# A graph network and expert layer: one-hot operations placed singly between key comparisons, first products stored unscaled

### Which function is being tuned?

```python
ew = jnp.clip(jnp.abs(_safe(edge_weight)), 1e-06, None)
deg = jax.ops.segment_sum(ew, col, num_segments=N) + 1.0
dis = jax.lax.rsqrt(deg)
for W, b, g, be in ((W1, b1, ln_g1, ln_b1), (W2, b2, ln_g2, ln_b2)):
    h_res = h
    xw = h @ W
    norm = dis[row] * ew * dis[col]
    agg = jax.ops.segment_sum(norm[:, None] * xw[row], col, num_segments=N)
    agg = agg + (dis * dis)[:, None] * xw + b
    h = relu(layernorm(agg, g, be)) + h_res
...
x = x + h                                    # h began as layernorm(x)
x = x + moe_ffn(layernorm(x))                # top 2 of 16 experts
```

### Which lines change?

The three operations of a one-hot group become single steps. From the fifth pair on, two steps follow every comparison, up to the 79th pair; in the first 25 of these pairs the two statistics operations of one tile of `x` stand among them. TensorE's degree products follow pair by pair. As the degrees now come later, the first products are stored without their scale, from s = 84 instead of s = 116, through a bank of their own (taken from the key rows, which keep three), and ScalarE scales the stored tiles in place after `dis` is known. The first tile of the pass waits for the scaled tiles one at a time.

```diff
-KBANKS = 4
+KBANKS = 3
...
-DEG_STEP = 3
-DEG_ROUNDS = -(-len(DEG_COLS) // DEG_STEP)
+HOT_FIRST, HOT_STEP = 4, 2
+HOT_LAST = HOT_FIRST + (3 * len(DEG_COLS) - 1) // HOT_STEP
 LOWS = -(-NT * P // 512)
-LOW_CHUNK = DEG_ROUNDS + 5
-T_DEG, T_VAR, T_APPLY, T_TAB, TAB_STEP = (DEG_ROUNDS + 2) * CH, (DEG_ROUNDS + 6) * CH, (DEG_ROUNDS + 7) * CH, 116, 3
+LOW_CHUNK = 8
+P_PASSED, P_SHIFT, P_DEG = 14, 32, HOT_LAST + 4
+T_VAR, T_APPLY, T_TAB, TAB_STEP, T_DEG, T_SCALE = 60, 66, 84, 3, 2 * P_DEG, 2 * P_DEG + 6
+
+
+def hot_pair(i):
+    return HOT_FIRST + (3 * i + 2) // HOT_STEP
+
+
...
-                def chunk(n):
-                    for s in range(n * CH, (n + 1) * CH):
-                        if s % 2 == 0:
-                            compare(s // 2)
-                        if 0 <= s - T_APPLY - 1 < PAIRS:
-                            guard_h(s - T_APPLY - 1)
-                    if n > 1:
-                        weigh(n - 1)
-
-                def one_hot(i):
+                hi_at = {}
+
+                def one_hot(j):
+                    i, part = divmod(j, 3)
                     c = DEG_COLS[i]
-                    if i >= DRING:
-                        dve.wait_ge(hot_used, i - DRING + 1)
-                    dve.tensor_tensor(hot_hi[:, i % 2, :, :], hi_ref[:, :, :],
-                                      dst_hi[:, c:c + DG].rearrange("p (a g) -> p a g", a=1).to_broadcast([P, NT, DG]),
-                                      ALU.is_equal).then_inc(v, 1)
-                    n[0] += 1
-                    at = n[0]
-                    dve.tensor_tensor(hot[:, i % DRING, :, :], lo_ref,
-                                      dst_lo[:, c:c + DG].rearrange("p (a g) -> p a g", a=1).to_broadcast([P, P, DG]),
-                                      ALU.is_equal)
-                    dve.wait_ge(v, at)
-                    dve.tensor_tensor(hot_w[:, i % DRING, :, :, :],
-                                      hot_hi[:, i % 2, :, :].rearrange("p (a n) g -> p a n g", a=1).to_broadcast([P, 3, NT, DG]),
-                                      w_parts[:, :, c:c + DG].rearrange("p k (a g) -> p k a g", a=1).to_broadcast([P, 3, NT, DG]),
-                                      ALU.mult).then_inc(hot_ready, 1)
-
-                chunk(0)
+                    if part == 0:
+                        dve.tensor_tensor(hot_hi[:, i % 2, :, :], hi_ref[:, :, :],
+                                          dst_hi[:, c:c + DG].rearrange("p (a g) -> p a g", a=1).to_broadcast([P, NT, DG]),
+                                          ALU.is_equal).then_inc(v, 1)
+                        n[0] += 1
+                        hi_at[i] = n[0]
+                    if part == 1:
+                        if i >= DRING:
+                            dve.wait_ge(hot_used, i - DRING + 1)
+                        dve.tensor_tensor(hot[:, i % DRING, :, :], lo_ref,
+                                          dst_lo[:, c:c + DG].rearrange("p (a g) -> p a g", a=1).to_broadcast([P, P, DG]),
+                                          ALU.is_equal)
+                    if part == 2:
+                        dve.wait_ge(v, hi_at[i])
+                        dve.tensor_tensor(hot_w[:, i % DRING, :, :, :],
+                                          hot_hi[:, i % 2, :, :].rearrange("p (a n) g -> p a n g", a=1).to_broadcast([P, 3, NT, DG]),
+                                          w_parts[:, :, c:c + DG].rearrange("p k (a g) -> p k a g", a=1).to_broadcast([P, 3, NT, DG]),
+                                          ALU.mult).then_inc(hot_ready, 1)
+
+                def pair(p):
+                    compare(p)
+                    j = (p - HOT_FIRST) * HOT_STEP
+                    t = p - HOT_FIRST
+                    if 0 <= j < 3 * len(DEG_COLS):
+                        one_hot(j)
+                    if 0 <= t < NT:
+                        if t == 0:
+                            dve.wait_ge(x_in, 32)
+                        if t >= 2:
+                            dve.wait_ge(x_var, t - 1)
+                        dve.bn_stats(stats[:, t % 2, :], xin[:, t, :]).then_inc(x_stats, 1)
+                    if 0 <= j + 1 < 3 * len(DEG_COLS):
+                        one_hot(j + 1)
+                    if 0 <= t < NT:
+                        dve.wait_ge(x_stats, t + 1)
+                        dve.bn_aggr(mv[:, t, :], stats[:, t % 2, :]).then_inc(x_var, 1)
+                    if p % 2 and p > 4:
+                        weigh(p // 2 - 1)
+                    for k in range(2):
+                        if 0 <= 2 * p + k - T_APPLY - 1 < PAIRS:
+                            guard_h(2 * p + k - T_APPLY - 1)
+
+                pair(0)
+                pair(1)
                 link(dve.tensor_copy(work_i[:, :], dst_c))
                 link(dve.tensor_scalar(work_i[:, :], work_i[:, :], 7, None, ALU.logical_shift_right))
                 link(dve.tensor_copy(dst_hi, work_i[:, :]))
                 weigh(0)
                 link(dve.scalar_tensor_tensor(dst_lo, dst_hi, -float(P), dst_c, ALU.mult, ALU.add))
-                chunk(1)
-                at_chunk = 2 + DEG_ROUNDS
-                for c in range(2, CHUNKS):
-                    chunk(c)
-                    for i in range((c - 2) * DEG_STEP, min(len(DEG_COLS), (c - 1) * DEG_STEP)):
-                        one_hot(i)
-                    if c == at_chunk - 1:
+                for p in range(2, PAIRED):
+                    pair(p)
+                    if p == P_PASSED:
+                        for k in range(SC):
+                            ins = dve.tensor_scalar(passed[:, k, :], low[:, 0:NT * P], end_dst[:, k, 1:2], None, ALU.is_gt)
+                        ins.then_inc(passed_ready, 1)
+                    if p % 2 and 0 <= p // 2 - LOW_CHUNK < LOWS:
+                        k = p // 2 - LOW_CHUNK
+                        a = k * BANK
+                        w = min(BANK, NT * P - a)
+                        dve.wait_ge(low_ps, k + 1)
+                        dve.tensor_tensor(low[:, a:a + w], low[:, a:a + w], bank(3, 0, w), ALU.add).then_inc(low_ready, 1)
+                        if k == LOWS - 1:
+                            link(dve.memset(low[:, NT * P:NT * P + 1], 1e6))
...
+                    if p == P_DEG:
                         dve.wait_ge(hot_used, len(DEG_COLS))
                         dve.tensor_reduce(deg[:, :], bank(6, 0, 3 * NT).rearrange("p (c n) -> p n c", c=3), AX_X, ALU.add).then_inc(deg_ready, 1)
                         link(dve.memset(xt, 0.0))
-                    if c == at_chunk:
+                    if p == P_DEG + 2:
                         dve.wait_ge(std_deg, 1)
                         dve.reciprocal(dis[:, :], dis[:, :]).then_inc(dis_ready, 1)
-                        dve.wait_ge(x_in, 32)
-                    for t in range((c - at_chunk) * 7, min(NT, (c - at_chunk + 1) * 7)) if c >= at_chunk else ():
-                        link(dve.bn_stats(stats[:, 0, :], xin[:, t, :]))
-                        ins = dve.bn_aggr(mv[:, t, :], stats[:, 0, :])
-                        if t < NT - 1:
-                            link(ins)
-                        else:
-                            ins.then_inc(var_ready, 1)
-                    if c == at_chunk + 1:
-                        for k in range(SC):
-                            ins = dve.tensor_scalar(passed[:, k, :], low[:, 0:NT * P], end_dst[:, k, 1:2], None, ALU.is_gt)
-                        ins.then_inc(passed_ready, 1)
-                    if 0 <= c - LOW_CHUNK < LOWS:
-                        k = c - LOW_CHUNK
-                        a = k * BANK
-                        w = min(BANK, NT * P - a)
-                        dve.wait_ge(low_ps, k + 1)
-                        dve.tensor_tensor(low[:, a:a + w], low[:, a:a + w], bank(6, 0, w), ALU.add).then_inc(low_ready, 1)
-                        if k == LOWS - 1:
-                            link(dve.memset(low[:, NT * P:NT * P + 1], 1e6))
-                    if c == at_chunk + 4:
-                        dve.wait_ge(std_ready, 1)
-                        link(dve.reciprocal(rstd[:, :], rstd[:, :]))
-                        dve.scalar_tensor_tensor(shift0[:, :], mv[:, :, 0], -1.0, rstd[:, :], ALU.mult, ALU.mult).then_inc(shift_ready, 1)
...
-                    act.activation(tab[q][:, t, :], bank(6, 0, D), ACT.Copy,
-                                   scale=dis[:, t:t + 1]).then_inc(tab_ready[q], 1)
+                    if q == 0:
+                        act.activation(tab[0][:, t, :], bank(3, 0, D), ACT.Copy).then_inc(prod_read, 1)
+                    else:
+                        act.activation(tab[1][:, t, :], bank(6, 0, D), ACT.Copy,
+                                       scale=dis[:, t:t + 1]).then_inc(tab_ready[1], 1)
 
...
+                    if s == T_SCALE:
+                        act.wait_ge(dis_ready, 1)
+                        act.wait_ge(prod_read, NT)
+                        for t in range(NT):
```

(48 more changed lines are left out.)

### What does the profiler show before the change?

The page is one execution under the profiler, slowest core; times in us unless marked ns, Lnnn a source line. Parts: engine busy times, 40 slices in busy tenths (PEclk is TensorE's granted clock), DMA queues, the critical chain, the costliest instruction groups (busy, mean ns, idle before and its releaser), DMA issues. The chain is left out here.

```text
span 1369.1 us, 19411 instructions
## 1 busy us (share of the span) xinstructions
PE 1085.9 (79%) x6336; PEld 930.6 (68%) x6337; DVE 791.4 (58%) x2169; ACT 267.3 (20%) x601; POOL 612.0 (45%) x602
## 2 busy tenths in 40 slices
PE   2888249999999978787999999999507999999400
PEld 1666128888888866676888888888406888888400
DVE  8999989333444432234388888888732333333197
ACT  0000064111111111012112111111203333333110
POOL 3788777777777777720011111111113444444100
PEclk9999999999999998898999999999857999999755
DMA  9996012234333221220453544543593222222363
GB/s 353 404 403 258 1 52 95 67 133 145 106 136 105 89 97 49 97 96 3 151 170 132 176 149 150 179 133 119 180 326 118 66 62 66 62 66 62 115 197 100
DMA packets 82832, 187.08 MB, mean 137 GB/s; under 512 B 29298, under 2 KB 65020, under 8 KB 73020
## 3 DMA queue, kind: packets, MB, share of 16 engines
q1 hardware_dynamic: 46600, 155.75, 31.6%
q0 software_dynamic: 19776, 15.76, 4.5%
q10 hardware_dynamic: 16372, 14.55, 3.4%
HBM read 125.39 MB, written 60.60 MB: 136 GB/s over the span
## 5 line engine op out<-in xcount | busy, mean ns | idle before, releaser
L401 POOL DMA_INDIRECT weights_by_cell<-w_cell,cell x391 | 434.9, 1112 | 143.2 <-issue 115.2
L1092 PE MATMUL ps<-x,w 128*128 128x256 f32 x1300 | 302.0, 387 | 24.8 <-DMA w<-weights_by_cell 24.5
L1092 PE MATMUL ps<-w 128*128 128x256 f32 x1300 | 303.2, 384 | 1.1 <-ACT w L815 1.1
L1092 PEld LDWEIGHTS ps<-x,w 128*128 128x128 f32 x1300 | 250.5, 195 | 61.4 <-DMA w<-weights_by_cell 26.8
L1092 PEld LDWEIGHTS ps<-w 128*128 128x128 f32 x1300 | 243.0, 191 | 33.0 <-ACT w L815 2.6
L456 POOL DMA_INDIRECT token_and_home_of_slot<-pair,slot_id x50 | 49.7, 995 | 354.9 <-DVE slot_id L724 347.0
L1238 PEld LDWEIGHTS ps<-xt,w1s 128*128 128x128 f32 x944 | 114.8, 194 | 25.2 <-issue 14.6
L1238 PE MATMUL ps<-xt,w1s 128*128 128x128 f32 x944 | 117.3, 278 | 17.6 <-ACT w1s L1296 11.9
L1336 DVE TENSOR_SCALAR hidt<-ps,b1t 128x128 f32<-128x128 f32 x232 | 65.6, 344 | 113.4 <-PE ps L1238 113.1
L554 DVE TENSOR_TENSOR layer<-ps,w 128x1024 bf16<-128x1024 f32 x98 | 115.8, 1215 | 1.4 <-PE ps L933 1.0
L1247 PE MATMUL ps<-w,hidt 128*128 x464 | 111.4, 384 | 0.0
(11 more groups left out here) (226 smaller groups left out, 1210.0 us busy)
## 6 DMA issues: line engine op xcount, KB each, us to landing
w<-weights_by_cell SPq DMA_DIRECT2D x49, 1600.0 KB, 7.0
weights_by_cell<-w SPq DMA_DIRECT2D x26, 1600.0 KB, 9.3
w<-in_L_ffn_w_dram SPq DMA_DIRECT2D x32, 512.0 KB, 10.9
weights_by_cell<-w_cell,cell POOLq DMA_INDIRECT x391
ya<-expert_rows_by_token SPq DMA_DIRECT2D x8, 640.0 KB, 7.9
after_gnn_plus_beta<-hot ACTq DMA_DIRECT2D x25, 128.0 KB, 1.7
x1t<-after_gnn_plus_beta SPq DMA_DIRECT2D x5, 640.0 KB, 9.3
w<-in_x_dram ACTq DMA_DIRECT2D x1, 3072.0 KB
```

What stands on the lines that cost most here:

```text
L401: pool.indirect_dma_start(adj[:, :], bass.IndirectOffsetOnAxis(ap=cell[0:m, c:c + 1].bitcast(U32), axis=0), w_cell[0:m, n, half * CH + j:h ...
L1092: mm = pe.matmul(bank(k % 2, 0, D), ring[:, place_of(k), s * P:(s + 1) * P], tab[q][:, s, :], start=(s == 0), stop=(s == NT - 1))
```

### What were the times without the change?

| What | Value |
|---|---|
| median of 3 runs (lowest) | 1379.24 us (1372.43) |
| profiled execution, its span | 1370.83 us, 1369.1 us |
| busy, of the span: TensorE, VectorE, ScalarE, GpSimd | 79%, 58%, 20%, 45% |
| key comparisons, L554 | 98 of 1215 ns mean |
| one-hot operations, L582, L587, L591 | 50 each of 251, 682, 461 ns mean |
| statistics of `x`, L617, L618 | 25 each of 424, 182 ns mean |
| scattered writes to the table, L401 | 391, from 35.2 to 589.2 us |
| first aggregation pass, L1092 | from 249.0 to 622 us |
| second aggregation pass, L1092 | from 622 to 974 us |

### Did it help?

Change in run time: +1.3%.

The change made the kernel slower: 1395.4 us median (ten runs, 1387.18 to 1399.69) against 1377.46 us (median of ten), a ratio of 1.0129 with a 95% interval of 1.0105 to 1.0153. One of the ten runs of the kernel before took 1987.07 us, the others 1372.43 to 1380.35; the ratio is that of the others. The profiled execution took 1399.99 us, with a span of 1398.3 us.

The account below looks back on a forecast made before the run. The prediction took GpSimd's scattered-write rate to bound the first pass: a loss of 33 to 63 us against 43, so GpSimd ends 10 us earlier to 20 us later; it forecast 1370 us, range 1338 to 1397.

Parts of the forecast that it names:

- What bounds the pass: First aggregation pass: it ends when GpSimd's scattered writes have placed the cells; set-up length would be absorbed by later tiles.
- the list of what the change moves: Set-up: 150 one-hot operations kept, two after each of 75 comparisons; ScalarE's scaling in place, before the pass, costs nothing.
- GpSimd's end as 10 us earlier to 20 us later: GpSimd's scattered writes: loss of 33 to 63 us after the change against 43 us before.
- the good end of that sum: GpSimd's scattered writes: loss of 33 us against 43 us, so GpSimd ends 10 us earlier.
- the upper end: Whole kernel: 1397 us, top of the range; slower by over 2% was given 0.10.
- a loss to held writes of 33 to 63 us: Set-up pairs: 33 us in 50 pairs without statistics, some 30 us more if statistics operations let no held write through.
- what was put down for them: One-hot blocks in the kernel before: 29 writes take 81 us instead of 37.5 us, costing 43 us.
- one write per pair of comparisons: In the 50 pairs without statistics: one write per pair of 1.95 us, 0.66 us lost each, 33 us.
- whether the short statistics operation lets a held write through: In the 25 pairs with statistics: if so, two writes and little loss; if not, some 30 us more.

### Why was the prediction wrong?

**The main cause is the wait for `x`.** The change put VectorE's first statistics operation from behind the 40th comparison to behind the fifth. There, at 35.7 us, `x` had not landed; its wait ended at 78.25 us. In these 42.6 us VectorE ran nothing: there were no comparisons either, no sums, and GpSimd's scattered writes, whose rate sets the end of the first aggregation pass, stopped for 44.2 us. Putting this wait alone into the kernel before made it slower by 2.5% (1411.57 against 1376.67 us). Taking it out of the changed kernel, with the statistics begun behind the 27th comparison, made that 2.0% faster than the kernel before (1348.52 us).

**What bounds the pass: right.** The prediction said that the first pass ends by the last scattered write, and that the length of the set-up hardly counts. In all five kernels the pass ends 33 to 35 us after the last write starts, while its own start moves by 50 us. Where start and last write moved opposite ways, the end went with the last write: compare the last two rows.

| Kernel | first pass starts | last write | pass ends | after the last write |
|---|---|---|---|---|
| before | 249.0 | 589.2 | 622.4 | 33.2 |
| before, with the wait for `x` | 287.7 | 633.0 | 667.2 | 34.2 |
| after | 280.8 | 612.4 | 647.3 | 34.9 |
| after, statistics later | 241.1 | 564.6 | 598.4 | 33.8 |
| after, `x` ahead of the blanking | 238.2 | 571.8 | 605.7 | 33.9 |

The five rows are those of the profiled executions.

**The step that failed: the list of what the change moves.** The prediction added up what held GpSimd's writes from the one-hot operations alone, and gave GpSimd's end as 10 us earlier to 20 us later. It took the statistics operations for short work between the one-hot steps and never asked when their input arrives; a wait for `x` stands in no term. The end moved by +23.2 us, and 44.2 us of standing still is what the sum lacked. The kernel before waits for `x` only at 137 us, where it costs nothing, so no row of its trace shows when `x` lands. But its trace has the DMA engines full from 30 to 100 us, and the diff shows the wait moved to the fifth pair (start:end, length, busy us of TensorE, its weight loads, VectorE, ScalarE and GpSimd, granted clock, share and GB/s of the DMA engines):

```profile
30.00:60.00 30.00, 23.11 (x217) 17.72 (x217) 29.86 (x59) 0.00 (x0) 18.97 (x15) 1.00 1.03 406
60.00:100.00 40.00, 33.92 (x299) 28.20 (x299) 40.00 (x84) 0.00 (x0) 35.97 (x14) 1.00 1.02 399
```

The forecast of 1370 us also took the good end of that sum; its middle, 5 us later, would have been a slightly slower kernel. That 1395.4 us still lies between 1338 and 1397 us is luck: the upper end was meant for held writes, and the wait is what brought the time there.

**The dealing: a gain that the sum did not allow.** The forecast was a loss to held writes of 33 to 63 us with single steps, against 43 us with the blocks of nine. A write of its own takes 0.96 us; what the writes lasted beyond that is the time for which they were held, most of it by one-hot steps. In the kernel before this is 171.32 - 126 x 0.96 = 50 us from 39 to 250 us; after, 139.12 - 112 x 0.96 = 32 us from 83 to 257 us, by when the one-hot steps are over; with the statistics later, 139.77 - 119 x 0.96 = 26 us from 40 to 216 us. The blocks cost about what was put down for them (72.46 - 29 x 0.96 = 45 us from 52 to 133 us, where they run); the single steps cost less. So dealing gave back 19 to 25 us: the last write came 24.6 us earlier where the wait for `x` was gone (564.6 against 589.2). The two terms make the result: 44 us of standing still less 19 us won leaves 25, near the 23 us by which the last write came late.

The forecast of one write per pair of comparisons did come true after the change, but only late in the set-up. From 193 us on each write begins within a one-hot step or 0.01 us ahead of one, is let go when the one-hot steps of that pair are over, ends 0.91 us into what follows them, and the next begins 0.30 us later: 1.90 us per write for a forecast of 1.95, and so 0.64 us lost for a forecast of 0.66. The count was wrong: 30 such writes, where the forecast had 50. Before that, 80 writes took 110 us, 1.38 us each: most of them begin inside a comparison and pass. In the pairs with statistics the prediction had left open whether the short statistics operation lets a held write through; it does (the write at 85.07 us took 1.06 us). What shifts the writes into the comparisons later on was not taken apart. One case is seen with the statistics later: there the writes take 1.38 to 2.55 us from 41.5 us on, until a sum of the low rows, late by 0.70 us, shifts them:

```profile
64.44 1.38 POOL L410 DMA_INDIRECT weights_by_cell<-w_cell,cell  x1 [0.30 <-issue]
...
65.78 0.69 DVE L643 TENSOR_TENSOR w<-w,ps 128x512 f32<-128x512 f32 x1 [0.70 <-PE ps L1038]
66.12 0.95 POOL L410 DMA_INDIRECT weights_by_cell<-w_cell,cell  x1 [0.30 <-issue]
```

The Trainium skill, "SBUF — State Buffer", section "SBUF: two separate sides", has VectorE and GpSimd share a pair of SBUF ports that only one of them holds at a time, a VectorE operation with two inputs in SBUF (as the one-hot steps are) against a GpSimd operation that reads SBUF. The trace agrees for nearly every write that begins in a one-hot step: it ends 0.91 us after the operation behind the one-hot steps has started. It agrees for the comparisons as well, which take one input from PSUM and let writes pass. The same page, that section of the Trainium skill, gives the pair to whichever starts first for its whole instruction, while the other waits; here the measurement decides otherwise, for the write at 153.47 us and the one-hot step 0.29 us into it both took their usual time. That it is the reading of the cell numbers from SBUF which is held, no run here shows.

**Late x.** `x` is 3.2 MB, issued from 7 us on and there at 78 us, some 45 GB/s (an estimate from these numbers) while the DMA engines moved about 400 GB/s, most of it blanking of the table. With the blanking held back behind `x` from its third transfer on, `x` was there by 26.6 us and the kernel took 1353.46 us. So it was the company and not the load itself. The Trainium skill, "DMA: Bandwidth & Descriptors", section "Queues, rings and completion order", says that each DMA engine takes turns between its queues by whole packets; that fits a load of 1 KB rows which loses against large transfers, but no run here changed the size of the rows.

**What stays open.** How much of the held time each of the shifting operations saves was not taken apart, nor why the two kernels without the wait differ by 5 us (1348.52 and 1353.46). The medians lie 18 us apart and the two profiled executions 29 us: the profiled run of before was faster than all ten timed ones, that of after slower than all ten. So the times of stages, which are those of the profiled executions, overstate the difference by some 11 us.

### What carries over to other kernels?

Before an operation is moved earlier in an in-order queue, look up when its inputs land, in the trace and not in the program's order: a wait that costs nothing at 137 us can cost 43 us at 36 us, and everything behind it in that queue waits as well. A load that shares the DMA engines with bulk transfers should be issued ahead of them, or its first use left late. Where another engine is held up by runs of an operation, dealing them singly helps only as far as that engine's next start falls outside them.

### What did the runs show of the hardware that was not expected?

- A scattered write of GpSimd is held if it begins while a one-hot step runs (1.70 us instead of 0.96), but one that began 0.29 us before such a step was not: it took 0.95 us, and the step its usual 0.25 us. One that began at the seam of two one-hot steps passed as well, in 0.96 us, and the second step took 0.52 us instead of 0.46.
- A 3.2 MB load took 71 us beside an unbroken row of 1.6 MB transfers, and under 20 us with only two of them beside it.
